# A vision tower on one core: attention weights loaded and sorted at a different point, and a different order of ScalarE's copies in the mixing

## What was changed

In the start the first half of `qkv_raw` is no longer issued when the patches are stored but when the first features have landed, as the second half was already. Its sorting is divided anew: VectorE takes q and k of half 0, and after its start also v of both halves; ScalarE takes q of half 1, after the copy of `tok0`; GpSimd takes k of half 1, after its start. The semaphore for the sorted weights is split in two, and TensorE waits for `v_sorted` only ahead of the first `values`. TensorE's fillers are 16 and 4 in place of 8 and 10. In the mixing, in every part that has both c and n, ScalarE runs `fold` after the copies of `o00` and `pT10`, where it ran ahead of them.

```diff
--- before.py
+++ after.py
@@ -302,7 +302,8 @@
         rows_landed = sem("rows_landed")
         tok_w_landed = sem("tok_w_landed")
         qkv_landed = [sem(f"qkv_landed{k}") for k in range(KH)]
-        qkv_sorted = sem("qkv_sorted")
+        qk_sorted = sem("qk_sorted")
+        v_sorted = sem("v_sorted")
         out_w_landed = sem("out_w_landed")
         small_w_landed = sem("small_w_landed")
         image_landed = sem("image_landed")
@@ -394,8 +395,6 @@
                     .then_inc(tok_w_landed, 16)
             for k in range(KH):
                 if k == 0:
-                    sync.wait_ge(patches_stored, 16)
-                else:
                     sync.wait_ge(features_landed, 32)
                 sync.dma_start(qkv_raw[:, k, :], qkv_w[k * P:(k + 1) * P, :]).then_inc(qkv_landed[k], 16)
             sync.dma_start(out_w_sb[:], out_w.rearrange("(c p) h -> p c h", p=P)).then_inc(out_w_landed, 16)
@@ -490,10 +489,6 @@
             pool.memset(fprobsT[:], 0.0)
             pool.memset(fv_heads[:], 0.0).then_inc(fv_heads_zero, 1)
 
-            pool.wait_ge(qkv_landed[1], 16)
-            by_kind = qkv_raw[:].rearrange("p k (m x c s) -> p k s m x c", m=PAIRS // 2, x=2, s=3)
-            pool.tensor_copy(v_by_side(1), by_kind[:, 1, 2]).then_inc(qkv_sorted, 1)
-
             def root(n, group):
 
                 _, moments, var_eps, rstd = small[n]
@@ -547,6 +542,9 @@
                     root("a", n)
 
             work(Part("start"))
+            pool.wait_ge(qkv_landed[1], 16)
+            by_kind = qkv_raw[:].rearrange("p k (m c s) -> p k s m c", m=PAIRS, s=3)
+            pool.tensor_copy(qk_w[:, 1, :, 1], by_kind[:, 1, 1]).then_inc(qk_sorted, 1)
 
             for name, src in (("ln1_g", ln1_g), ("ln1_b", ln1_b), ("ln2_g", ln2_g), ("ln2_b", ln2_b),
                               ("bq", bq), ("bk", bk), ("bv", bv)):
@@ -794,12 +792,15 @@
                 .then_inc(sides_ready, 1)
             dve.wait_ge(qkv_landed[0], 16)
             by_kind = qkv_raw[:].rearrange("p k (m c s) -> p k s m c", m=PAIRS, s=3)
-            for s in range(2):
-                dve.tensor_copy(qk_w[:, 0, :, s], by_kind[:, 0, s])
             by_side = qkv_raw[:].rearrange("p k (m x c s) -> p k s m x c", m=PAIRS // 2, x=2, s=3)
-            dve.tensor_copy(v_by_side(0), by_side[:, 0, 2]).then_inc(qkv_sorted, 1)
+            dve.tensor_copy(qk_w[:, 0, :, 0], by_kind[:, 0, 0])
+            dve.tensor_copy(qk_w[:, 0, :, 1], by_kind[:, 0, 1]).then_inc(qk_sorted, 1)
             work(Part("start"))
-            dve.wait_ge(qkv_sorted, 3)
+            dve.wait_ge(qkv_landed[1], 16)
+            for k in range(KH):
+                dve.tensor_copy(v_by_side(k), by_side[:, k, 2]).then_inc(v_sorted, 1)
+            dve.wait_ge(qk_sorted, 3)
+            dve.wait_ge(v_sorted, 2)
             work(Part("first"))
             dve.wait_ge(rows_landed, 32)
 
@@ -1022,11 +1023,11 @@
                     exps("c", of_bank(3), part, score, "s3", D1 ** -0.5)
                     for g in range(2):
                         from_ring(turn, part, f"pT0{g}", probsT[:, 0, g], lambda bank: bank[:].rearrange("p (m t) -> p m t", t=P))
+                if c is not None:
+                    from_ring(mix, part, "o00", oT[:, 0, 0:KO // 2], lambda bank: bank[:].rearrange("p (a t) -> p a t", t=P))
+                    from_ring(turn, part, "pT10", probsT[:, 1, 0], lambda bank: bank[:].rearrange("p (m t) -> p m t", t=P))
                 if n is not None and c is not None:
                     fold(part)
-                if c is not None:
-                    from_ring(mix, part, "o00", oT[:, 0, 0:KO // 2], lambda bank: bank[:].rearrange("p (a t) -> p a t", t=P))
-                    from_ring(turn, part, "pT10", probsT[:, 1, 0], lambda bank: bank[:].rearrange("p (m t) -> p m t", t=P))
                 if c is not None:
 
                     if f is not None:
@@ -1037,6 +1038,10 @@
                     if c is not None:
                         act.wait_ge(h1_moved, per_group(1, c, 1))
                     from_ring(proj, part, "tok0", h1[:, 0], lambda bank: bank[:, 0:HID])
+                    if part.kind == "start":
+                        act.wait_ge(qkv_landed[1], 16)
+                        by_kind = qkv_raw[:].rearrange("p k (m c s) -> p k s m c", m=PAIRS, s=3)
+                        act.activation(qk_w[:, 1, :, 0], by_kind[:, 1, 0], ACT.Copy).then_inc(qk_sorted, 1)
                 if f is not None:
                     turn.wait_full(act, part, "z2T")
                     for k in range(KH):
@@ -1051,12 +1056,9 @@
             store_patches(act, 0)
             load_features(act, 0)
             fold(Part("start"))
-            act.wait_ge(qkv_landed[1], 16)
-            by_kind = qkv_raw[:].rearrange("p k (m c s) -> p k s m c", m=PAIRS, s=3)
-            act.activation(qk_w[:, 1, :, 0], by_kind[:, 1, 0], ACT.Copy)
-            act.activation(qk_w[:, 1, :, 1], by_kind[:, 1, 1], ACT.Copy).then_inc(qkv_sorted, 1)
             work(Part("start"))
-            act.wait_ge(qkv_sorted, 3)
+            act.wait_ge(qk_sorted, 3)
+            act.wait_ge(v_sorted, 2)
             work(Part("first"))
             act.wait_ge(columns_ready, 1)
             act.wait_ge(sides_ready, 2)
@@ -1162,6 +1164,8 @@
             def values(part, b):
 
                 step = f"v{b}"
+                if part.kind == "first" and b == 0:
+                    pe.wait_ge(v_sorted, 2)
                 proj.wait_empty(pe, part, step)
                 for k in range(KH):
                     for side in range(2):
@@ -1365,12 +1369,12 @@
 
             pe.wait_ge(consts_made, 3)
             pe.wait_ge(patches_stored, 16)
-            keep_busy(8)
+            keep_busy(16)
             pe.wait_ge(features_landed, 32)
-            keep_busy(10)
+            keep_busy(4)
             pe.wait_ge(tok_w_landed, 32)
             work(Part("start"))
-            pe.wait_ge(qkv_sorted, 3)
+            pe.wait_ge(qk_sorted, 3)
             first = Part("first")
             work(first)
 
```

More of the change, by code:

```diff
@@ L1024, in work @@
                         from_ring(turn, part, f"pT0{g}", probsT[:, 0, g], lambda bank: bank[:].rearrange("p (m t) -> p m t", t=P))
-                if n is not None and c is not None:
-                    fold(part)
                 if c is not None:
@@ L1029, in work @@
                     from_ring(turn, part, "pT10", probsT[:, 1, 0], lambda bank: bank[:].rearrange("p (m t) -> p m t", t=P))
+                if n is not None and c is not None:
+                    fold(part)
                 if c is not None:
```

## What the kernel has to compute

```python
# x: 32 images of 3 x 128 x 128; everything is float32
h = patches(x, 16) @ W                      # 64 tokens per image, 768 features -> 256
h = h + attn(layernorm(h), W_qkv, W_out)    # 16 heads of 64; columns of W_qkv are (head, dim, q|k|v)
h = h + ffn(layernorm(h))                   # layernorm, 16 heads of 16, layernorm, then the expert
                                            # (of 8) with the highest gate value, for each token
```

## The kernel as it stood

| | |
|---|---|
| median of 3 runs | 766.02 us (765.07 to 766.22) |
| profiled execution, its own time and its span | 765.72 us, span 764.0 us |
| mean granted TensorE clock | 0.947 of full speed |
| busy: PE, DVE, ACT, POOL | 648.4 us (85%), 367.1, 246.6, 211.2 |
| first features: issued by ACTq, both halves | from 16.36 us on, 1.33 us for the two issues |
| first half of qkv_raw: issued by SPq | 16.36 us |
| qkv_raw, two loads of 1536 KB: issue to landing | 6.4 and 7.8 us |
| first product with the token weights (L1122) begins | 31.96 us |
| granted clock from 42 to 44 us, and from 50 to 58 us | 0.50 and 1.00 |

### Its profile

One profiled execution on the slowest core, in us unless ns is written; L12 is line 12 of the kernel. 1 busy time (PEld: TensorE's weight loads), 2 busy tenths in 40 slices (PEclk: granted clock), 3 DMA queues, 4 the chain that ended last, 5 costly groups with the idle time before them and its releaser, 6 DMA issues.

```text
span 764.0 us, 16934 instructions
## 1 busy us (share of the span) xinstructions
PE 648.4 (85%) x6439; PEld 530.6 (69%) x6440; DVE 367.1 (48%) x891; ACT 246.6 (32%) x479; POOL 211.2 (28%) x344
## 2 busy tenths in 40 slices
PE   1588999999999999999999999954403999999995
PEld 1574785885785786786785786743303999999994
DVE  0125358358458448547547636725412444344341
ACT  0315135235325424434433523512111323323220
POOL 2052005104203303213212312302161233333332
PEclk9999999999999999999999999976656999999998
DMA  8763140050050041032023000079346111211110
GB/s 191 234 168 91 42 126 2 21 145 0 0 158 7 0 121 44 0 99 66 0 82 82 0 1 2 2 274 374 123 173 253 41 50 48 59 54 42 55 38 0
DMA packets 31195, 62.45 MB, mean 82 GB/s; under 512 B 2543, under 2 KB 19472, under 8 KB 29249
## 3 DMA queue, kind: packets, MB, share of 16 engines
q1 hardware_dynamic: 27184, 52.98, 23.3%
q0 software_dynamic: 3072, 7.54, 3.0%
q10 hardware_dynamic: 912, 1.57, 0.8%
HBM read 43.45 MB, written 19.55 MB: 82 GB/s over the span
## 4 chain that ended last, share of the span: by engine, by line
PE 74%; DVE 9%; issue 5%; DMA 4%; ACT 4%; POOL 3%; ACTq 0%; DVEq 0%; POOLq 0%; SPq 0%
PE proj L1107 25%; PE mix L1107 11%; PE score L1107 11%; PE proj L1169 6%; PE proj L1122 6%; DVE max_f L650 3%; PE turn L1218 3%; PE mix L1254 2%; PE score L1187 2%; POOL slot_rows L581 2%; PE score L1204 2%; ACT folds L971 2%; PE mix L1236 2%; DVE fprobs L652 1%; DMA features<-patches 1%
## 5 line engine op out<-in xcount | busy, mean ns | idle before, releaser
L1107 PE MATMUL proj<-zT,qk_w 128*128 128x256 f32 x512 | 118.2, 385 | 1.4 <-ACT zT L938 1.4
L1107 PEld LDWEIGHTS proj<-zT,qk_w 128*128 128x128 f32 x512 | 96.0, 192 | 16.6 <-issue 1.8
L1107 PEld LDWEIGHTS score<-slot_inT,w_now 128*128 128x128 f32 x736 | 87.2, 195 | 5.4 <-issue 2.4
L1107 PE MATMUL score<-slot_inT,w_now 128*128 128x128 f32 x736 | 87.7, 278 | 3.7 <-issue 2.1
L1107 PE MATMUL mix<-expert_w,midT 128*128 x368 | 83.3, 379 | 0.7 <-DVE slot_out L907 0.7
L1107 PEld LDWEIGHTS mix<-expert_w,midT 128*128 128x128 f32 x368 | 68.1, 190 | 9.4 <-issue 1.1
L508 POOL TENSOR_TENSOR fprobs<-fprobs,rsum_f 128x512 f32<-128x512 f32 x32 | 32.7, 1042 | 142.2 <-DVE rsum_f L659 142.2
L1085 ACT ACTIVATE midT<-score,b_now 128x128 f32<-128x128 f32 x92 | 26.2, 368 | 122.3 <-PE score L1107 122.3
L1107 PE MATMUL proj<-out_w_sb,oT 128*128 128x256 f32 x256 | 59.1, 384 | 7.3 <-ACT oT L938 6.7
L1169 PE MATMUL proj<-v_w,zT 128*64 128x512 f32 x256 | 60.0, 601 | 2.9 <-DVE qkT L683 2.9
L1107 PEld LDWEIGHTS proj<-out_w_sb,oT 128*128 128x128 f32 x256 | 47.3, 190 | 16.3 <-issue 9.9
(11 more groups left out here) (177 smaller groups left out, 1072.4 us busy)
## 6 DMA issues: line engine op xcount, KB each, us to landing
expert_w<-in_L_ffn_w SPq DMA_DIRECT2D x16, 1024.0 KB, 12.7
image_rows<-in_x SPq DMA_DIRECT2D x8, 768.0 KB, 5.3
slot_in<-slot_rows SPq DMA_DIRECT2D x23, 256.5 KB, 2.6
patches<-patch_rows SPq DMA_DIRECT2D x7, 768.0 KB, 4.3
features<-patches SPq DMA_DIRECT2D x14, 384.0 KB, 4.9
slot_rows<-empty_row SPq DMA_DIRECT2D x6, 769.5 KB, 7.4
qkv_raw<-in_L_attn_W_qkv SPq DMA_DIRECT2D x2, 1536.0 KB, 7.1
tok_w_sb<-in_L_tok_W SPq DMA_DIRECT2D x2, 768.0 KB, 11.2
```

The costliest lines, as they stand in the source:

```text
L1107: ins = pe.matmul(out_ap, lhsT, rhs, start=(n == 0), stop=(n == len(pairs) - 1))
```

## Expected

TensorE, busy most of the span and in program order, was taken to pass its waits on to the end. From 766.0 us, 5.0 for the start and 6.2 for the mixing were subtracted, giving 754.8 us, range 752 to 759.

## Measured

Run time went down by 1.3%.

The kernel after takes 756.0 us as the median of 4 runs (755.25 to 757.02), beside 766.12 us (765.07 to 768.39) of the kernel before in the same series. The ratio is 0.9865, with a 95% interval of 0.984 to 0.989. The profiled execution took 756.32 us, with a span of 754.6 us (764.0 before).

The account below looks back on a forecast made before the run.

Parts of the forecast that it names:

- the order of ScalarE's copies in the mixing: In the loop's mixing: TensorE's 1.07 us wait per round for ScalarE's o00 copy goes; 6.2 us gained over six rounds.
- the later fold: In the mixing: ScalarE's fold, moved behind the copies, ends near 435 us, before the tokens need it.
- the weights load behind the features: In the start: without half a qkv load beside them, the first features land at about 22 us, not 27.5.
- The second half of the weights: In the start: both qkv halves load behind the features, about 6.5 then 5 us, so half 1 lands near 33.5 us.
- The qk products: In the start: they begin at 37.0 us in place of 41.99, with ScalarE's sorting in front of its zT copies.
- the ways to slower: Late half 1, VectorE and GpSimd slowing each other in sorting, clock loss, late fold: together about 769 us; slower has chance 0.03.
- the size of the start's gain: In the start: 5.0 us gained at the beginning of the qk products, counted whole in the sum.
- the longer pause: In the start: a possible way to slower, costing more of TensorE's clock than the 2 us around 42.

## Looking back

### Why the prediction came near, and which of its steps failed

Predicted were 754.8 us (752 to 759), as 5.0 us gained in the start and 6.2 in the mixing; measured were 756.0 beside 766.12.

**Main cause: the order of ScalarE's copies in the mixing.** It made up 5.93 of the 9.4 us by which the span fell. It was said that TensorE waits 1.07 us in each of six rounds for ScalarE's half of the copy to `oT`, which stands behind ScalarE's fold, and that without the fold ahead the output product would begin with VectorE's half as the last. With that reordering alone the kernel took 760.95 us beside 766.93 (ratio 0.9914, 0.9894 to 0.9934), and the loop became 5.95 us shorter in the profile. In the kernel with the whole change it is 5.93 us, 0.99 for each round, where 6.2 was predicted in all. In the last round VectorE's half ends at 423.03, but it is not the last: by the profile TensorE itself is in its transposes until 423.18, and the product begins behind them at 423.27 without a wait. It was also said that the later fold would end before the token products need it: it ends at 426.23, and they begin at 428.31. The loop passes the gain on whole, since TensorE is busy nearly all the way around: for 328.1 of the 340 us from 92 to 432 us in the kernel before.

**Second cause: the weights load behind the features.** It was said that half a weight load beside the first features makes them late, and that alone they would land at about 22 us. They landed at 22.67 in place of 27.5, and with only that load put back early at 27.01; then the time was 761.64 us (ratio 0.9937), and nothing of the start's gain was left. In that profile the products with the token weights also ran at a granted clock of 0.50 at first and took 7.51 us in place of 5.45, so not all of the loss is the later landing. The second half of the weights was put at 33.5 and landed at 33.04. With the start's part of the change alone the kernel took 761.91 us (ratio 0.9941, 0.9922 to 0.996).

**A right number for a wrong reason.** The qk products (those of `zT` with `qk_w`) were predicted to begin at 37.0 us, because ScalarE's sorting would stand in front of its copies of zT. They began at 37.24, which was luck: ScalarE had ended its sorting at 34.61 and then waited 1.44 us for TensorE's transposes. What held these up was VectorE's writing of `z`, 1.94 us in place of 0.80, beside GpSimd's sorting copy. That these two engines slow each other stood in the prediction only for the sorting, among the ways to slower. With that copy moved to VectorE, `z` took 0.78 us and the qk products began at 35.59. The Trainium skill, page "SBUF — State Buffer", section "Who interferes with whom", says that VectorE and GpSimd share one pair of ports, that `tensor_scalar` is among the operations that can claim it when its operands allow, and that whichever starts first keeps the other out to its end. The trace agrees with the order: GpSimd began at 33.81, ahead of VectorE at 33.88, and ended at 35.35; the first half of `z` took 1.63 us and ended at 35.51. As such a half took 0.41 to 0.47 us in the kernel before, and only 0.16 us lie between the two ends, the trace does not show that VectorE was kept out to the very end.

**The step that failed: the size of the start's gain, 5.0 us.** It was taken at the beginning of the qk products and passed on whole; that the longer pause costs more clock stood only among the ways to slower. The gain was 4.75 us there, and 3.62 us at the end of the qk products: these took 16.72 us in place of 15.59, with the granted clock at 0.50 from 36 to 42 us, behind a stretch with 0.45 us of TensorE work in 4 us. With sixteen more fillers (matmuls that nothing reads) in that stretch the clock stayed at 1.00 from 32 to 46 us, the products took 14.05 us, and the kernel took 752.72 us (ratio 0.981, 0.9789 to 0.983). The fillers that the change has lie ahead of the token products, and the pause that costs lies behind them. That pause, TensorE's wait for `z`, grew from 3.08 to 4.28 us by the stretched writing of `z`, so GpSimd's copy stands behind part of this loss too: in the three profiles with a wait of 3.08 us (the kernel before, the one with the mixing alone reordered, the one with the copy on VectorE) the qk products took 15.59 to 16.05 us, and in the three with 4.27 or 4.28 us and no fillers (the kernel after, the one with the start alone, the one with the load early) 16.17 to 16.72. These are single profiles. A further 0.60 us were lost in the first mixing of the profiled execution alone, at a granted clock of 0.57 to 0.58 from 66 to 74 us; the profiles of the other kernels do not show the loss. With 3.62 us for the start and 5.93 for the mixing the sum would have been 766.0 - 3.6 - 5.9 = 756.5 us.

### What to carry to other kernels

When a copy stands ahead of the one that TensorE waits for in the same engine's program, move it behind, and check only when its own reader comes: here six waits of a microsecond were worth more than a rearranged start. A gain at the beginning of a stretch of TensorE work is not yet a gain at its end: here TensorE waits ahead of it for a serial chain on other engines, that wait grew by 1.2 us, and the granted clock behind it was 0.50 from 36 to 42 us; so price the clock in, shorten the chain, or fill the wait. When work is moved to GpSimd, look at what VectorE does in the same microsecond, above all where that lies on the critical chain.

### What the runs showed of the hardware

- The same start does not always get the same clock. The start up to the qk products is the same in the kernel before and in the one with the mixing alone reordered, with TensorE idle from about 20.2 to 27.5 us. In the second the granted clock was 0.57 from 32 to 34 us and 0.64 from 40 to 42 us, in the first 1.00 and 0.93, and the qk products began 1.34 us later. This limits what single profiles of this kernel can tell.
- The clock column can mislead at the start. In the kernel before it stands at 1.00 from 24 to 32 us, but the twenty records of fillers from 27.51 us on took 4.37 us, 0.22 us each. At a granted clock of 1.00, in the kernel with sixteen more fillers, 32 such records took 3.84 us, 0.12 us each; at 0.50, in the kernel with the mixing alone reordered, twenty took 4.64 us. So these fillers ran at the lower level in the kernel before as well.
- The loop has no such spread: in the profiles of all eight kernels it took 340.39 us with the fold ahead, twice, and 334.44 to 334.56 with the fold behind.
- Two lengths of filler in the same pause of 4.3 us came out differently. With 2.27 us of them the clock still fell, about 2 us later, and the time could not be told from that without; with 3.84 us of them it stayed at 1.00 from 32 to 46 us.
